# Later W loads, shorter load lead on ScalarE, and a column-tiled projection in a two-layer graph kernel

### What does this kernel compute?

```python
q = x @ wq.T + bq; k = x @ wk.T + bk; v = x @ wv.T + bv
q2 = heads(q @ wiq.T + biq); k2 = heads(k @ wik.T + bik); v2 = heads(v @ wiv.T + biv)
scores = einsum('hnd,hmd->hnm', q2, k2) / 8 + mask        # mask from the edges and their types
o = softmax(scores) @ v2                                    # 16 heads of 64
x1 = layernorm(x + o @ wo.T + bo)
h = x1 @ W;  al, ar = h @ a_l, h @ a_r
e = exp(-leaky_relu(al[src] + ar[dst]))                     # 3168 edges
agg = segment_sum(e * h[dst], src) / (segment_sum(e, src) + 1e-5)
out = layernorm(x1 + elu(agg))
```

### Which lines change?

The chunk scales' iota on GpSimd and shift on VectorE come ahead of the first transpose. `project` makes each 128-row block in two column tiles of 64. The score products alternate between two PSUM banks, an even and an odd head in turn. W's parts stand behind tiles 16 to 19 instead of 14 to 17. ScalarE's loads have new places: a tile is issued about five units (tiles or W parts) ahead of the one just evacuated.

```diff
--- before.py
+++ after.py
@@ -64,7 +64,7 @@
     T_WQ, T_WK, T_WIQ, T_WIK, T_WV, T_WIV, T_WO = [TPM * m for m in range(7)]
     BANDED_OUT = (T_WQ, T_WK, T_WV, T_WO)
 
-    GAT_W_AFTER = (14, 15, 16, 17)
+    GAT_W_AFTER = (16, 17, 18, 19)
 
     BANK_ORDER = (0, 2, 1, 3)
 
@@ -74,8 +74,9 @@
 
     HALVED_LOADS = 3
 
-    LOADS_AT = {0: (6,), 1: (7,), 2: (8,), 3: (9, 10), 4: (11,), 5: (12,), 6: (13,), 7: (14,), 9: (15,), 10: (16,),
-                12: (17,), 13: (18,), 14: (19,), 15: (20,), 16: (21, 22), 17: (23,), 18: (24,)}
+    TILE_LOADS_AT = {0: (5,), 1: (6,), 2: (7,), 3: (8,), 4: (9,), 5: (10,), 6: (11,), 7: (12,), 8: (13,), 9: (14,), 10: (15,), 11: (16,), 13: (17,), 15: (18,), 17: (19,), 18: (20, 21), 19: (22, 23, 24)}
+    GAT_W_LOADS_AT = {12: (0,), 14: (1,), 16: (2,), 17: (3,)}
+
 
     EVEN_BANDS, ODD_BANDS = (0, 1), (2, 3)
 
@@ -346,6 +347,8 @@
             link(nc.gpsimd.memset(ident[:, :], 0.0))
             nc.gpsimd.affine_select(out=ident[:, :], in_=ident[:, :], compare_op=ALU.not_equal, fill=1.0,
                                     base=0, pattern=[[-1, P]], channel_multiplier=1).then_inc(ident_ready, 1)
+            nc.gpsimd.iota(chunk_exp[:, :], pattern=[[EXP_STEP, EC]], base=EXP0, channel_multiplier=0
+                           ).then_inc(chunk_exp_ready, 1)
             for m, b in enumerate((bq, bk, bv, bo)):
                 pool.dma_start(bias_rows[KC * m:KC * m + KC, :].rearrange("k (a d) -> k a d", a=4),
                                b.rearrange("(a k d) -> k a d", a=4, k=KC)).then_inc(bias_in, 16)
@@ -373,8 +376,6 @@
             link(nc.gpsimd.memset(small[:, MHALF:MHALF + 1], -0.5))
             link(nc.gpsimd.memset(spread_weight[0:LOW, :], float(N)))
             link(nc.gpsimd.memset(spread_weight[LOW:2 * LOW, :], 1.0))
-            nc.gpsimd.iota(chunk_exp[:, :], pattern=[[EXP_STEP, EC]], base=EXP0, channel_multiplier=0).then_inc(chunk_exp_ready, 1)
-            pool.wait_ge(chunk_exp_ready, 1)
             link(nc.gpsimd.iota(node_ids[:, :], pattern=[[1, N]], base=0, channel_multiplier=0,
                                 allow_small_or_imprecise_dtypes=True))
             link(nc.gpsimd.tensor_copy(own_place[0:LOW, :], ident[0:LOW, 0:LOW]))
@@ -463,7 +464,7 @@
                     "p (c n) -> p c n", c=4), ACT.Copy).then_inc(xT_ready, 1)
             for j in range(2):
                 load_half(act, 2, j, ODD_BANDS)
-            for tile in range(3, NRAW):
+            for tile in range(3, 5):
                 load(act, tile, ODD_BANDS)
             act.wait_ge(bias_psum, 1)
             nc.scalar.activation(biasT[:, :], misc[2][:, 0:NB * KC], ACT.Copy).then_inc(bias_ready, 1)
@@ -530,8 +531,10 @@
                         "p (k c) -> p k c", k=4), ACT.Copy).then_inc(edge_cols_ready, 1)
                     nc.scalar.activation(gat_a_cols[:, :], misc[3][:, P:P + NA], ACT.Copy
                                          ).then_inc(gat_a_cols_ready, 1)
-                for later_tile in LOADS_AT.get(tile, ()):
-                    load(act, later_tile, ODD_BANDS)
+                for ahead in TILE_LOADS_AT.get(tile, ()):
+                    load_bands(act, ahead, ODD_BANDS)
+                for g in GAT_W_LOADS_AT.get(tile, ()):
+                    load_gat_w(act, g, ODD_BANDS)
                 if tile == 3:
                     act.wait_ge(edge_cols_ready, 1)
                     act.wait_ge(pool_const, 1)
@@ -694,6 +697,9 @@
             nc.vector.tensor_copy(x_band[:, :].rearrange("p (k a d) -> p a k d", k=KC, a=4),
                                   x_nodes[:, :].rearrange("p (a k d) -> p a k d", k=KC, a=4)
                                   ).then_inc(x_band_ready, 1)
+            dve.wait_ge(chunk_exp_ready, 1)
+            nc.vector.tensor_single_scalar(chunk_scale_i[:, :], chunk_exp[:, :], MANTISSA,
+                                           op=ALU.logical_shift_left).then_inc(chunk_scale_ready, 1)
             transpose_tile(0)
 
             def products_with_a(ks):
@@ -750,9 +756,6 @@
                                                    in1=etw_all[:, :], op0=ALU.mult, op1=ALU.min
                                                    ).then_inc(etw_pre, 1)
                     dve.wait_ge(xT_ready, 2)
-                    dve.wait_ge(chunk_exp_ready, 1)
-                    nc.vector.tensor_single_scalar(chunk_scale_i[:, :], chunk_exp[:, :], MANTISSA,
-                                                   op=ALU.logical_shift_left).then_inc(chunk_scale_ready, 1)
                 if tile in (13, 14):
                     side = tile - 13
                     dve.wait_ge(gat_a_cols_ready, 1)
@@ -959,13 +962,16 @@
                 if tile == 17:
                     pe.wait_ge(acc_read, T_WV)
                     pe.wait_ge(keys_compared, len(KEY_GROUPS))
-                    for b in BANK_ORDER:
-                        for hh in HEADS_OF[b]:
-                            rows = slice(HD * (hh % 2), HD * (hh % 2) + HD)
-                            last = nc.tensor.matmul(misc[b][0:N, slot_of(hh) * N:(slot_of(hh) + 1) * N],
-                                                    q2T[rows, hh // 2, :], k2T[rows, hh // 2, :],
-                                                    start=True, stop=True)
-                        last.then_inc(scores_psum, 1)
+                    for even, odd in (BANK_ORDER[0:2], BANK_ORDER[2:4]):
+                        for slot in range(4):
+                            for b in (even, odd):
+                                hh = HEADS_OF[b][slot]
+                                rows = slice(HD * (hh % 2), HD * (hh % 2) + HD)
+                                last = nc.tensor.matmul(misc[b][0:N, slot * N:(slot + 1) * N],
+                                                        q2T[rows, hh // 2, :], k2T[rows, hh // 2, :],
+                                                        start=True, stop=True)
+                                if slot == 3:
+                                    last.then_inc(scores_psum, 1)
             pe.wait_ge(edges_read, 1)
             pe.wait_ge(count_ready, 1)
 
@@ -995,11 +1001,12 @@
                 for j in js:
                     i = 2 * (t % 2) + j
                     for k in range(4 * g, 4 * g + 4):
-                        at = k * TR + j * P
-                        last = nc.tensor.matmul(misc[2 + t // 2][:, i * N:(i + 1) * N],
-                                                wt[:, tile % NWT, at:at + P], oT[:, k, :],
-                                                start=(i == 0 and k == 0), stop=(k == KC - 1),
-                                                skip_group_check=True)
+                        for c in range(0, P, PE_COLS):
+                            at = k * TR + j * P + c
+                            last = nc.tensor.matmul(misc[2 + t // 2][c:c + PE_COLS, i * N:(i + 1) * N],
+                                                    wt[:, tile % NWT, at:at + PE_COLS], oT[:, k, :],
+                                                    start=(i == 0 and k == 0), stop=(k == KC - 1),
+                                                    skip_group_check=True)
                 if g == 1:
                     last.then_inc(tile_done, 1)
 
```

### Where does the old version spend its time?

The page is one execution under the profiler, slowest core; times in us unless marked ns, Lnnn a source line. Parts: engine busy times, 40 slices in busy tenths (PEclk is TensorE's granted clock), DMA queues, the critical chain, the costliest instruction groups (busy, mean ns, idle before and its releaser), DMA issues.

```text
span 147.1 us, 4217 instructions
## 1 busy us (share of the span) xinstructions
PE 123.8 (84%) x1750; PEld 111.2 (76%) x1750; DVE 104.1 (71%) x205; ACT 53.4 (36%) x158; POOL 77.3 (53%) x76
## 2 busy tenths in 40 slices
PE   5967959968955999998594979999999999999920
PEld 5856949856955999997594967777799998877820
DVE  0267666899999998875607999997899024854462
ACT  3202121068937202031101389994664300053210
POOL 6998699999002900000055078899989993100010
PEclk9999999999999999999999599999999999999997
DMA  4999999999999999999999999999100000000003
GB/s 126 276 303 317 342 348 347 351 345 346 349 352 345 345 347 345 349 350 344 346 347 346 346 342 348 348 329 289 59 2 0 0 4 0 0 0 0 4 0 107
DMA packets 36180, 34.75 MB, mean 236 GB/s; under 512 B 2984, under 2 KB 35952, under 8 KB 36160
## 3 DMA queue, kind: packets, MB, share of 16 engines
q1 hardware_dynamic: 17920, 17.37, 38.2%
q10 hardware_dynamic: 17696, 16.98, 37.1%
q0 software_dynamic: 544, 0.12, 0.5%
HBM read 34.06 MB, written 0.39 MB: 234 GB/s over the span
## 4 chain that ended last, share of the span: by engine, by line
DMA 24%; PE 24%; DVE 21%; issue 19%; ACTq 8%; ACT 2%; POOLq 0%; POOL 0%; DVEq 0%
DVE wt L621 14%; PE misc L999 10%; DMA raw<-in_L_gnn_wv 9%; DMA raw<-in_L_gnn_wk 9%; PE wide L913 8%; DMA raw<-in_L_gnn_wq 5%; ACTq L313 4%; DVE scratch L632 4%; ACTq L298 2%; PE acc L976 2%; ACTq L305 2%; PE acc L1044 1%; DVE small L686 1%; DVE probs L674 1%; PE wide L1082 1%
## 5 line engine op out<-in xcount | busy, mean ns | idle before, releaser
L621 DVE STREAM_TRANSPOSE wt<-raw 128x1024 f32<-128x1024 f32 x56 | 66.0, 1219 | 18.1 <-DMA raw<-in_L_gnn_wv 7.4
L431 POOL TENSOR_TENSOR wa_prod<-gat_w_sb,gat_a_all 128x1024 f32<-128x1024 f32 x14 | 32.3, 2326 | 32.1 <-DMA gat_w_sb<-in_L_gnn_W 23.7
L899 PE MATMUL acc<-xT,wt 128*64 128x96 f32 x768 | 36.7, 255 | 10.3 <-DVE wt L621 7.6
L899 PEld LDWEIGHTS acc<-xT,wt 128*64 128x64 f32 x768 | 34.2, 142 | 13.4 <-issue 7.4
L499 ACT ACTIVATE wa_prod<-wa_prod 128x1024 f32<-128x1024 f32 x14 | 14.7, 1053 | 9.5 <-POOL wa_prod L431 6.8
L913 PE MATMUL wide<-wt,vT 128*96 128x256 f32 x64 | 14.5, 380 | 1.1 <-DVE wt L621 1.1
L999 PE MATMUL misc<-qT,wt 128*128 128x96 f32 x128 | 14.9, 276 | 0.0
L999 PEld LDWEIGHTS misc<-qT,wt 128*128 128x128 f32 x128 | 14.7, 192 | 0.1
L899 PE MATMUL acc<-qT,wt 128*64 128x96 f32 x256 | 11.2, 247 | 3.1 <-ACT q2T L481 1.6
L899 PEld LDWEIGHTS acc<-qT,wt 128*64 128x64 f32 x256 | 10.7, 137 | 3.6 <-ACT q2T L481 1.8
L913 PEld LDWEIGHTS wide<-wt,vT 128*96 128x96 f32 x64 | 10.1, 163 | 4.2 <-issue 1.2
(11 more groups left out here) (170 smaller groups left out, 163.4 us busy)
## 6 DMA issues: line engine op xcount, KB each, us to landing
raw<-in_L_gnn_wk SPq DMA_DIRECT2D x8, 256.0 KB, 12.5
raw<-in_L_gnn_wk ACTq DMA_DIRECT2D x8, 256.0 KB, 13.1
raw<-in_L_gnn_wiq SPq DMA_DIRECT2D x8, 256.0 KB, 11.6
raw<-in_L_gnn_wiq ACTq DMA_DIRECT2D x8, 256.0 KB, 12.3
raw<-in_L_gnn_wik SPq DMA_DIRECT2D x8, 256.0 KB, 10.7
raw<-in_L_gnn_wik ACTq DMA_DIRECT2D x8, 256.0 KB, 10.9
gat_w_sb<-in_L_gnn_W SPq DMA_DIRECT2D x8, 256.0 KB, 12.2
gat_w_sb<-in_L_gnn_W ACTq DMA_DIRECT2D x8, 256.0 KB, 12.6
```

The source lines that it names most:

```text
L431: nc.gpsimd.tensor_tensor(wa_prod[:, turn % 2, :], w_cols[:, k, :], gat_a_all[:, side, :], ALU.mult).then_inc(wa_prod_ready, 1)
L621: nc.vector.transpose(o, i).then_inc(wt_ready, 1)
L899: last = nc.tensor.matmul(acc[turn % 2][c:c + PE_COLS, j * N:(j + 1) * N], wt[:, slot, at:at + PE_COLS], rhs[:, k, :], start=(k == 0), sto ...
```

### What were the times without the change?

| what | value |
|---|---|
| measured time | 148.7 us |
| profiled execution: time, span | 148.87 us, 147.1 us |
| mean granted TensorE clock | 0.982 |
| busy PE, VectorE, ScalarE, GpSimd | 123.8, 104.1, 53.4, 77.3 us |
| DMA | 34.75 MB, about 348 GB/s from 15 to 95 us |
| GpSimd idle ahead of its W products, until W has landed | 23.7 us |
| a W load of 256 KB, issue to landing | 12.2 us (SyncE), 12.6 us (ScalarE) |

### What was expected?

PE set the pace before; GpSimd's products and ScalarE's last add-up, at about 126 us, were to end some 5 us past PE's 121.51 even with the projection shorter: 148.7 + 5 = 153.7, say 153.5 us, range 148 to 158.

### Did it help?

The edit cost 10.7% of the run time.

The changed kernel takes 164.9 us where the kernel before takes 148.8 us: ratio 1.107, 95% interval 1.104 to 1.109.

The account below looks back on a forecast made before the run.

Parts of the forecast that it names:

- Slower: Whole kernel: slower than before at chance 0.67, against within 2% at 0.22 and faster at 0.11.
- the prediction's sum: Whole kernel: 148.7 us plus 5 for the last add-up ending past PE's 121.51, 153.7, say 153.5 us.
- the term for the lead: ScalarE's loads: no loss priced; the lead entered only as W's fourth part being issued after tile 17's evacuation.
- the price of W's late landing: GpSimd and ScalarE add-ups: W lands at 85, last add-up moves from 116.00 to about 126, some 5 us past PE.
- The projection's 3.3 us: PE's projection: two 64-wide matmuls at 0.089 us replace one 128-wide at 0.115, 3.3 us saved over 128 blocks.
- the rival of a harmless change: W's loads and ScalarE's wait: little wait, projection gain remains, 145.5 us; chances faster 0.11, within 2% 0.22.
- The prediction's way to the other side: Same rival: transfers stay full, W lands near 78, ScalarE no longer blocks on its queue, 145.5 us.

### Why was the prediction wrong?

The prediction was 153.5 us, with a range of 148 to 158; the changed kernel took 164.9 us.

**Main cause of the outcome.** From tile 7 on, ScalarE's loads are issued too few units ahead. With W left in its new, later place and only ScalarE's loads put back to where the kernel before had them, the kernel took 147.1 us, ratio 0.982; with W put back and the five-unit lead kept it took 162.9 us, ratio 1.089; with the long lead restored only from tile 7 on it took 147.0 to 148.5 us, ratio 0.990. The changed kernel itself has ratio 1.107. One unit more of lead at every place gave 1.049.

**Why five units are too few.** A tile needs both queues' halves, and ScalarE issues its half only when it evacuates an older tile. That closes a round: in the changed kernel ScalarE issues its half of tile 17 at tile 13's evacuation (62.35 us), the half lands 10.44 us after its second issue, and with transpose, product and evacuation tile 17 is done at 77.45, where ScalarE issues tile 19 and W's last part. In this round of 15.1 us ScalarE issues four units (tile 17, a part of W, tile 18, another part), 3.8 us each, while 1 MB at 348 GB/s takes 3.0 us; even five in such a round would be 3.0 us each, with nothing to spare. So ScalarE's queue runs dry while SyncE's goes on. The DMA queues of the changed kernel from 64.8 to 68.2 us (packets, MB, busy share; q1 is SyncE's, q10 ScalarE's):

```profile
DMA packets 707, 0.69 MB, mean 202 GB/s; under 512 B 37, under 2 KB 707, under 8 KB 707
...
q1 hardware_dynamic: 625, 0.60, 99.6%
q10 hardware_dynamic: 82, 0.08, 14.2%
```

From 55 to 88 us ScalarE's queue moved 4.74 MB and SyncE's 5.74 in the changed kernel, together 320 GB/s; with six units of lead 5.08 and 5.58; in the kernel before 5.68 and 5.67, at 346 GB/s. The stream is now paced by ScalarE's rounds and no longer by the transfer rate. The kernel before issued six to nine units ahead, and its chain has one landing in this stretch; in the changed kernel three stand in a row, 31.1 us. From the chain of the kernel before:

```profile
64.19 13.95 DMA raw<-in_L_gnn_wv
```

The Trainium skill, "DMA: Bandwidth & Descriptors", section "Queues, rings and completion order", says that each DMA engine takes turns between the queues that have work for it. With both queues full the trace agrees: in the kernel before each moved 2.60 MB from 62.35 to 77.45 us. It does not show turns for a queue that had run dry: ScalarE had issued its half of tile 17 by 63.2 us, and yet SyncE's queue moved nearly all of the bytes up to 68.2. Why that half started so late is not shown.

**Slower: right, but not by the path that was priced.** The prediction named a wait: after tile 17, ScalarE stands in its first add-up for GpSimd's first product, which needs all of W, and the loads of tiles 20 on come behind it. The profile shows that wait, 15.61 us. Taking it away alone, by moving the two add-ups behind tile 19's load issues, gave 159.4 us, a single time, so it is some 5 us of the 16. That the prediction's sum also had 5 us for the late W is chance: it took them from the last add-up, which did not set the end. How the rest divides between the round and the wait when both are there was not separated further; a lead of six units shortens both (the wait to 11.81 us) and gave 156.3 and 156.9 us.

**First step that failed: the term for the lead was left out.** The prediction took the five-unit lead only as the place where W's last part is issued, and priced no loss of its own for tiles 16 to 19. The lead is the larger term: 162.9 us with W back in its old place and the add-up's wait down to 1.82 us.

**Second step: the price of W's late landing went by the wrong path.** It was sized by W landing at 85 us and by GpSimd's last add-up, which was to move from 116 to about 126 us and stand some 5 us past PE's old 121.5. W was complete at about 91.4, the last add-up came at 136.1, and neither set the end: PE reached the products with W only at 139.8. What set it was the sentence that the prediction said and did not price, that the loads of tiles 20 to 24 come behind the wait. ScalarE issued tile 20 at 93.65 instead of 69.16, and the first wiv product started at 105.6 instead of 87.8, 17.8 us later, after 13.62 us of idle PE. ScalarE's first issue of tile 20 in the kernel before:

```profile
69.16 1.47 ACTq L294 DMA_DIRECT2D raw<-in_L_gnn_wiv  x1
```

**The projection's 3.3 us were right in size, and partly given back.** Its matmuls took 14.9 us in 128-wide blocks and 11.4 us in pairs of 64, a gain of 3.5 us. The groups on the profile pages, before and after:

```profile
L999 PE MATMUL misc<-qT,wt 128*128 128x96 f32 x128 | 14.9, 276 | 0.0
...
L1006 PE MATMUL misc<-qT,wt 128*64 128x96 f32 x256 | 11.4, 248 | 1.2 <-DVE qT L730 1.2
```

With both load changes undone, the other three changes together (early chunk scales, paired score products, column tiles) were worth a ratio of 0.984: about 1 us of the gain returned as a wait of 0.96 us for VectorE's evacuation ahead of the second half of the projection. The Trainium skill, "TensorEngine Tiling (Array Packing)", section "Tiling Modes", says that different tiles can load weights and multiply in parallel; the trace agrees, a pair taking 0.089 us against 0.115 us for one 128-wide block.

**Against the rival of a harmless change.** The prediction's way to the other side, W landing near 78 with ScalarE no longer held up by its own issues, did not occur here. Something like it shows with the long lead: with W later the ratio is 0.982, with W in its old place 0.984, no difference that can be measured.

### What carries over to other kernels?

Where a load is issued by an engine that also consumes, its place in the program fixes how many units are on their way; compare the time of a whole round (issue, landing, use, evacuation) divided by the units issued in it with the time of one unit on the transfers, 3.8 against 3.0 us here. Where two queues each bring half of a tile, look at the bytes of each: the one that falls behind (4.74 against 5.74 MB here) sets the pace. Where one wait delays several things, price each of them and take the one that ends last; here the loads behind the wait, not the work that the wait was for.

### What did the runs show of the hardware that was not expected?

With one queue moving data, the DMA engines were as busy as with two and moved far less. The longest wait for a single event on SyncE's load line in the changed kernel (waiting line, releaser, us in total, times, longest):

```profile
SPq L299 <- DVE wt L624: 35.3, 13, 16.0
```

SyncE's loads of wo, issued at 88.56 us, were its last until 105.40; after 93.65 only ScalarE issued. Windows of the changed kernel in that time (window, its length, busy time and instructions of PE, PEld, VectorE, ScalarE, GpSimd, granted clock, DMA share, GB/s):

```profile
98.00:101.00 3.00, 0.00 (x0) 0.00 (x0) 0.00 (x0) 2.62 (x11) 0.00 (x0) 0.50 0.96 208
101.00:105.00 4.00, 0.00 (x0) 0.00 (x0) 2.00 (x2) 1.96 (x11) 2.34 (x1) 0.50 1.13 204
```

The DMA share is 0.96 to 1.13 at 204 to 208 GB/s, against 1.10 at 347 GB/s from 55 to 88 us in the kernel with the long lead from tile 7 on. It is not ScalarE's queue as such: from 91 to 93.6 us, when SyncE's alone moved data, the rate was 192 GB/s. Each queue here fills its own 64 partitions, so whether the lone queue or its 64 partitions set the lower rate was not tried. The Trainium skill, "DMA: Bandwidth & Descriptors", section "Issuing engines are not separate DMA queues", says that issuing from several engines saves only the sequencer's time. These rows cannot test that, since a second queue here also brings the other 64 partitions. The engines' busy share told nothing of the lost rate; the GB/s did.

A queue that had run dry was slow to start again beside a full one: ScalarE's half of tile 17, issued at 62.35 to 63.2 us, had hardly moved by 68.2, and SyncE's next loads, issued from 105.40 us, had moved nothing by 110. How this comes about was not tried.

The granted clock in the two windows shown is 0.50, the 1.2 GHz level, after PE had stood idle from 92 us on, and the first 32 wiv products took 9.95 us against 7.12 at full clock in the kernel before: the wait cost 2.8 us more than its own length.
